# Dense build, softmax and pair pass of a graph kernel: scaled copies on ScalarE, 440 edge records in the build, other orders

## Chip, cores and metric

One core of a Trainium2 chip runs the whole program. The time is the device time of one execution in microseconds (us); the kernel before took 5842.64 us, the median of 3 runs (5841.92 to 5843.71).

## What is computed

Four residual graph layers over N = 3125 nodes of 64 features and E = 103125 edges sorted by `dst` (33 to a node on average); each takes the layer-normalised, rectified `x`. The change touches the second to fourth.

```
h = relu(layernorm(x)); x = x + gatv2(gelu(gatv2(h, heads=4)), heads=1)
h = relu(layernorm(x))
e = (h @ head_w)[src] + (h @ tail_w)[dst] + rel_w[etype]
a = exp(e - max over dst) / sum over dst
x = x + segment_sum(a * h[src], dst)
h = relu(layernorm(x)); twice: h = h / 2 + segment_sum(h[src] * edge_weight, dst) / 2; x = x + h
h = relu(layernorm(x)); p1 = tanh(h @ pp_W + pp_b)
pair = concat(p1[idx_i], p1[idx_j]) @ pi_W1 + pi_b1          # idx_i = src, idx_j = dst
i1 = einsum("ecb,eb->ec", (pair @ pi_W2).reshape(-1, 64, 8), edge_attr)
x = x + h.at[idx_i].add(tanh(i1 @ ii_W + ii_b))
```

## The kernel before

The program is a row of stages; each has its own buffers and semaphores and ends in a barrier of all engines (`Stage`, L85), so a stage lasts as long as its slowest engine. The stages that matter here, with the start of each in the profile:

- **Slot stage** (`edge_slots`, L3023, from 124 us). The pair pass wants the edges by source, in 98 windows of 32 nodes with room for 9 tiles of 128 edges. This stage ranks the edges and finds the row of each in `edge_rows`. `put_edges` (L213) then moves the records: one *put* is one indirect DMA on POOL's queue for one tile of 125 edges, ten words each; there are 825 (`TILES`). They are independent, need only the slots, and must be there when the pair pass begins (`wait_put`). So they are dealt out by hand over the stages in between, by numbers in the code.
- **Records** (`dense_records`, L1694, from 488 us): POOL puts, then gathers the edges by groups of five destinations once ten DMAs have laid out the lines (`lined`).
- **Build** (`dense_build`, L1816, from 596 us). Two dense matrices are made from one-hot products: one of edge weights, one of relation factors. There are 25 chunks `c` of 25 windows, in groups of five. DVE writes `same` (one-hot of the place), its product with the edge weight into `cell[..., 0, :]`, and `row` (one-hot); POOL writes the product with the relation factor into `cell[..., 1, :]` (L1883), with one or two puts between. PE makes 128x250 sums of two matmuls a window (L1900), ACT copies the two halves of 125 columns out to `full`, in different orders (L1912, L1914), and SP stores two matrices a chunk. The two inputs `own` that DVE reads beside SBUF lie in PSUM.
- **Tables and gather passes** (`node_tables` L552, `heads_pass` L2292, `thirds_pass` L2570; from 1196, 1334, 2475 and 2550 us).
- **Softmax** (`dense_softmax`, L1931, from 3747 us), 25 chunks `c` of 125 destinations. DVE masks (`mask`, L2059), takes the maximum (`find_top`, L2067), PE turns it, DVE makes the shift (`find_shift`: L2072, L2074, L2076, then diag L2080), PE widens it, DVE adds it (L2085), ACT takes the exponential (L2051), POOL multiplies by the relation factors (L1984) and does `SOFT_PUTS` puts, and PE aggregates 25 tiles (L2022). The tiles lie last in `share` and `term`, so PE reads its moving operand in steps of 25 words.
- **GCN** (`dense_gcn`, L2126, from 4194 us): two layers over the dense edge weights, loaded chunk by chunk; its POOL does puts only. Then `slot_tables` (L3202, from 4439 us).
- **Pair pass** (`slot_pairs`, L3241, from 4531 us), 98 windows of three iterations `k`, each of three tiles of 128 edges. POOL gathers the far rows of a tile (L3343, nine a window, at most four windows ahead of PE's `features`). PE's order in an iteration is `features`, `turn_back` of the iteration two before, `turn_edges` of the next, three `replicate`, `contract` of the one before, `aggregate` of the one two before, and the fourth `replicate`: there are three PSUM banks for `rep`, so the fourth waits until DVE's first product has freed one:

```
                    if k < KS:
                        replicate(k, range(3))
                    if 1 <= k <= KS:
                        contract(k - 1)
                    if k >= 2:
                        aggregate(k - 2)
                    if k < KS:
                        replicate(k, range(3, 4))
```

DVE makes `z` (four products an iteration, L3531) and per window the one-hots and the basis split in three; ACT copies between PSUM and SBUF. SP stores the sums by node in four cuts and loads them in another layout; `finish_slots` (L3564) adds them.

## Time and profile before

| | us |
|---|---|
| median of 3 runs | 5842.64 |
| the profiled execution | 5843.02 |
| its span, first to last instruction | 5841.1 |
| PE busy | 4431.9 (76%) |
| DVE busy | 3089.2 (53%) |
| ACT busy | 1797.8 (31%) |
| POOL busy | 4094.0 (70%) |
| mean granted TensorE clock | 0.82 of full |

PE is TensorE's matmul side, DVE VectorE, ACT ScalarE, POOL GpSimd, SP SyncE. Shares over the whole span say little here, as the stages have different limits; a window by stage says more. In a row of windows the columns are start and end, length, then for PE, PE's weight loads, DVE, ACT and POOL the busy us and the number of instructions, the granted TensorE clock (1.00 is 2.4 GHz, 0.50 is 1.2 GHz), the busy share of the 16 DMA engines and the GB/s moved. "issue" is idle time in which an engine waited for nothing that the profile shows. "A <- B" after an idle time names what ended it. An fp32 matmul shows as two instructions, an fp32 transpose as one.

### The profile page before, as it was taken

The numbers are of one execution on the slowest core, as the hardware profiler recorded it, in microseconds if no ns is written. First come the engines' busy times: TensorE is split into PE (matmuls) and PEld (weight loads), VectorE is DVE, ScalarE is ACT, GpSimd is POOL, SyncE is SP. The second block draws the span as 40 slices with busy tenths as digits, with TensorE's granted clock in tenths as the row PEclk, the third lists the DMA queues.
The fourth block names the chain that finished last, engine by engine and source line by source line (L and its number), as shares of the span: only waits on it lengthen the run. The fifth ranks groups of instructions, "written<-read, shape, count | busy, mean of one in ns | idle before, by whom it ended". The sixth has DMA issues, their size and how long they took to land. (4 is left out here: it accounts for less than half of the span.)

```text
span 5841.1 us, 107329 instructions
## 1 busy us (share of the span) xinstructions
PE 4431.9 (76%) x41206; PEld 2970.7 (51%) x41206; DVE 3089.2 (53%) x6008; ACT 1797.8 (31%) x4764; POOL 4094.0 (70%) x3669
## 2 busy tenths in 40 slices
PE   1930899937888888837777777488675899999997
PEld 1930788824555555512222222266574566666665
DVE  4940999924666666512222222488411666666665
ACT  0000444423444444411111111121101444444443
POOL 0676899867777777577777777188770777777773
PEclk9975999958999999955555555588796999999999
DMA  3101334334555555332232322133393221212111
GB/s 75 28 5 35 117 139 152 134 83 124 138 138 138 138 138 137 96 57 52 54 64 52 64 54 62 55 102 103 136 383 99 57 57 53 56 53 55 53 54 39
DMA packets 327063, 529.55 MB, mean 91 GB/s; under 512 B 195966, under 2 KB 226748, under 8 KB 310406
## 3 DMA queue, kind: packets, MB, share of 16 engines
q1 hardware_dynamic: 196663, 308.81, 16.5%
q0 software_dynamic: 128512, 213.37, 16.3%
q8 instruction: 327, 5.36, 0.4%
q14 instruction: 175, 1.43, 0.1%
q10 hardware_dynamic: 1386, 0.58, 0.0%
HBM read 411.46 MB, written 110.39 MB: 89 GB/s over the span
## 5 line engine op out<-in xcount | busy, mean ns | idle before, releaser
L216 POOL DMA_INDIRECT edge_rows<-edge_rec,slot x825 | 1013.6, 1229 | 354.8 <-issue 242.0
L3343 POOL DMA_INDIRECT slot_far<-far_rows,slot_rec x882 | 894.8, 1014 | 426.6 <-issue 246.7
L2656 POOL DMA_INDIRECT one_src_rows<-one_rows,win_src x882 | 859.2, 974 | 275.9 <-issue 268.6
L2356 POOL DMA_INDIRECT head_src_rows<-head_rows,win_src x882 | 839.6, 952 | 272.1 <-issue 256.4
L3531 DVE TENSOR_TENSOR slot_z<-slot_ps_rep,slot_hid 128x384 f32<-128x384 f32 x1176 | 601.1, 553 | 421.6 <-PE slot_ps_rep L3386 421.6
L1900 PE MATMUL dense_ps_made<-dense_cell,dense_row 128*128 128x250 f32 x2500 | 548.1, 377 | 24.9 <-POOL dense_cell L1883 15.6
L2376 PE MATMUL head_ps_m<-ident,head_src_rows 128*128 128x128 f32 x1764 | 355.8, 288 | 227.6 <-DMA head_src_rows<-head_rows,win_src 225.2
L1900 PEld LDWEIGHTS dense_ps_made<-dense_cell,dense_row 128*128 128x128 f32 x2500 | 468.7, 190 | 104.1 <-ACT dense_full L1914 36.0
L2507 DVE TENSOR_TENSOR head_pos<-head_ps_m,head_small 128x384 f32<-128x384 f32 x588 | 300.5, 553 | 360.3 <-ACT head_small L2455 347.2
L3397 PE MATMUL slot_ps_y<-slot_z,w_z 128*64 128x192 f32 x4704 | 448.5, 333 | 0.2 <-DVE slot_z L3531 0.2
L2675 PE MATMUL one_ps_m<-ident,one_src_rows 128*128 128x128 f32 x294 | 139.4, 474 | 368.7 <-DMA one_src_rows<-one_rows,win_src 368.7
L2376 PEld LDWEIGHTS head_ps_m<-ident,head_src_rows 128*128 128x128 f32 x1764 | 253.1, 143 | 300.1 <-DMA head_src_rows<-head_rows,win_src 273.9
L2778 DVE TENSOR_TENSOR one_pos<-one_ps_m,one_small 128x384 f32<-128x384 f32 x98 | 54.7, 558 | 642.5 <-ACT one_small L2743 642.5
L2455 ACT ACTIVATE head_small<-head_ps_m 128x384 f32<-128x384 f32 x588 | 254.6, 484 | 404.8 <-PE head_ps_m L2378 404.7
L3397 PEld LDWEIGHTS slot_ps_y<-slot_z,w_z 128*64 128x64 f32 x4704 | 312.5, 137 | 84.6 <-issue 50.9
L2378 PE MATMUL head_ps_m<-head_spread,head_xr 96*128 96x128 bf16 x1764 | 324.8, 223 | 0.0
L1883 POOL TENSOR_TENSOR dense_cell<-dense_same,dense_weight 128x1250 f32<-128x1250 f32 x125 | 285.2, 2281 | 21.5 <-DVE dense_same L1859 18.3
L2022 PE MATMUL soft_ps_flat<-soft_share,soft_aug 125*65 125x125 f32 x1250 | 287.9, 406 | 2.2 <-POOL soft_share L1984 2.2
L1912 ACT COPY dense_full<-dense_ps_made 128x125 f32<-128x125 f32 x625 | 173.9, 278 | 321.2 <-PE dense_ps_made L1900 321.2
L2675 PEld LDWEIGHTS one_ps_m<-ident,one_src_rows 128*128 128x128 f32 x294 | 53.8, 183 | 418.7 <-DMA one_src_rows<-one_rows,win_src 395.6
L2389 PE MATMUL head_ps_e<-head_pos,att_wide 128*64 128x384 f32 x1176 | 260.0, 521 | 0.0
L2022 PEld LDWEIGHTS soft_ps_flat<-soft_share,soft_aug 125*65 125x65 f32 x1250 | 217.3, 176 | 63.3 <-POOL soft_share L1984 2.3
(353 smaller groups left out, 9339.3 us busy)
## 6 DMA issues: line engine op xcount, KB each, us to landing
gcn_share<-dense_ew SPq DMA_DIRECT2D x50, 1562.5 KB, 15.4
dense_ew<-dense_full SPq DMA_DIRECT2D x25, 1562.5 KB, 5.6
dense_rel<-dense_full SPq DMA_DIRECT2D x25, 1562.5 KB, 9.5
soft_share<-dense_rel SPq DMA_DIRECT2D x25, 1562.5 KB, 6.6
head_rel_b<-win_rel SPq DMA_DIRECT2D x98, 288.0 KB
one_rel_b<-win_rel SPq DMA_DIRECT2D x98, 288.0 KB, 3.5
head_src_rows<-head_rows,win_src POOLq DMA_INDIRECT x882
one_src_rows<-one_rows,win_src POOLq DMA_INDIRECT x882
```

Source lines behind the costliest of these rows:

```text
L216: pool.indirect_dma_start(self.edge_rows, bass.IndirectOffsetOnAxis(ap=self.slot[:, t:t + 1], axis=0), self.edge_rec[:, t, :], None, bound ...
L1883: pool.tensor_tensor(cell[n % SLOTS][:, :, :, 1, :], same[:, n % 2, :, :, :], weight[:, c % 2, :, g * WN:(g + 1) * WN].unsqueeze(3).to_bro ...
L1900: mm = pe.matmul(made[w], row[r][:, half, w, :], cell[r][:, half, w, :, :], start=(half == 0), stop=(half == 1))
L2022: mm = pe.matmul(flat_ps[c % 2], aug[:, t, :], share[0:ET, c % RINGS, :, t], start=(t == 0), stop=(t == NT - 1))
L2356: pool.indirect_dma_start(src_rows[:, s, t, :], None, rows, bass.IndirectOffsetOnAxis(ap=core.win_src[:, w, t:t + 1], axis=0)).then_inc(ro ...
L2376: pe.matmul(to, src_rows[:, r, t, 1 + c * (P + 1):(c + 1) * (P + 1)], core.ident[:, :], start=True, stop=False, is_transpose=True)
L2378: mm = pe.matmul(to, xr[:, s, c * P:(c + 1) * P], spread[0:96, s, t * P:(t + 1) * P], start=False, stop=True)
L2507: last = v.tensor_tensor(pos[:, k % 2, c, :], m_ps[k % 2][c], small[:, k % 2, c, :], ALU.max)
L2656: pool.indirect_dma_start(src_rows[:, s, t, :], None, core.one_rows[t % GROUPS % 2], bass.IndirectOffsetOnAxis(ap=core.win_src[:, w, t:t + ...
L3343: pool.indirect_dma_start(far[:, s, t, :], None, core.far_rows, bass.IndirectOffsetOnAxis(ap=rec[:, w % RECS, t, 0:1], axis=0)).then_inc(r ...
L3397: mm = pe.matmul(y_ps[a_ * D:(a_ + 1) * D, :], core.w_z[:, c, :], of[:, a_], start=(c == 0), stop=(c == 3))
L3531: v.tensor_tensor(z[:, k % 2, r, :], rep[(4 * k + r) % 3], hid[:, k % 2, :], ALU.mult).then_inc(z_set, 1)
```

## The change

Puts per stage: slot 200 to 148, records 25 to 0, build 188 to 440, first table 85 to 70, second table 45 to 30, softmax 150 to 25, GCN 130 to 60, the p1 stage of `slot_tables` 2 to 10 (what is left of 10 asked for, before), its table 0 to 42 (all that remain).

In the build the product with the relation factor is made on ACT, as copies scaled by a column (`weigh`, two per window, for the group ahead of the one PE is at), and the two copies out become one, with both matrices in the order of tiles first. POOL only puts. In the softmax `share` and `term` lie tiles first; the two one-column `tensor_tensor` of `find_shift` become `tensor_scalar` with a column as the scalar; the aggregation is cut in two halves, the second done one iteration later, ahead of `widen_shift`. In the pair pass `rep` has four banks and the four `replicate` stand together, `turn_ps` shares a bank with `y_ps`; the 384 columns of an iteration lie in halves of 192 so that `contract` reads 192 contiguous ones and `turn_back` is three matmuls for six, two of them transposes; `aggregate` sums the three tiles of an iteration into three strips of 32 partitions of `out_ps`, and the three partial sums are stored, loaded and added apart.

```diff
-SOFT_PUTS = 6
+SOFT_PUTS = 1
+BUILD_PUTS = 440
...
-                core.put_edges(pool, 25)
...
-                for n in range(NT * GROUPS):
-                    c, g = n // GROUPS, n % GROUPS
-                    shape = [P, 2, WN, CELLS]
-                    pool.wait_ge(same_set, n + 1)
-                    if n >= SLOTS:
-                        pool.wait_ge(summed, (n - SLOTS + 1) * WN)
-                    pool.tensor_tensor(cell[n % SLOTS][:, :, :, 1, :], same[:, n % 2, :, :, :],
-                                       weight[:, c % 2, :, g * WN:(g + 1) * WN].unsqueeze(3).to_broadcast(shape),
-                                       ALU.mult).then_inc(shared, 1)
-                    core.put_edges(pool, 2 - n % 2)
+                core.put_edges(pool, BUILD_PUTS)
...
             @block.scalar
             def _(act):
+                def weigh(s, n, g, w):
+                    for half in range(2):
+                        mul = act.activation(cell[n % SLOTS][:, half, w, 1, :], same[:, n % 2, half, w, :], ACT.Copy,
+                                             scale=weight[:, s, half, g * WN + w:g * WN + w + 1])
+                    return mul
-                    for i in range(NT):
-                        if i == 0 and (not isinstance(c, int) or c >= 2):
+                    for g in range(GROUPS):
+                        last = isinstance(c, int) and c == NT - 1 and g == GROUPS - 1
+                        if g == 0 and (not isinstance(c, int) or c >= 2):
-                        act.wait_ge(summed, c * NT + i + 1)
-                        act.copy(full[:, s, 0, :].rearrange("p (l d) -> p l d", d=ET)[:, :, i * WN:(i + 1) * WN],
-                                 made[i % WN][:, 0:CELLS].rearrange("p (d l) -> p l d", d=WN))
-                        act.copy(full[:, s, 1, i * CELLS:(i + 1) * CELLS], made[i % WN][:, CELLS:2 * CELLS]
-                                 ).then_inc(moved, 1)
+                        if not last:
+                            act.wait_ge(same_set, c * GROUPS + (g + 2))
+                        for w in range(WN):
+                            i = g * WN + w
+                            if not last:
+                                mul = weigh(s if g + 1 < GROUPS else 1 - s, m * GROUPS + g + 1, (g + 1) % GROUPS, w)
+                                if w == WN - 1:
+                                    mul.then_inc(shared, 1)
+                            act.wait_ge(summed, c * NT + i + 1)
+                            act.copy(full[:, s, :, :].rearrange("p f (l d) -> p f l d", d=ET)[:, :, :, i * WN:(i + 1) * WN],
+                                     made[w][:, :].rearrange("p (f d l) -> p f l d", f=2, d=WN)).then_inc(moved, 1)
+                act.wait_ge(same_set, 1)
+                for w in range(WN):
+                    mul = weigh(0, 0, 0, w)
+                mul.then_inc(shared, 1)
...
-    RINGS, TERMS = 4, 3
+    RINGS, TERMS, MIDDLE = 4, 3, NT // 2 + 1
-        share = st.sb("share", [P, RINGS, ET, NT])
-        term = st.sb("term", [ET, TERMS, ET, NT])
+        share = st.sb("share", [P, RINGS, NT, ET])
+        term = st.sb("term", [ET, TERMS, NT, ET])
...
-                def aggregate(c):
+                def aggregate(c, tiles):
-                    for t in range(NT):
-                        mm = pe.matmul(flat_ps[c % 2], aug[:, t, :], share[0:ET, c % RINGS, :, t], start=(t == 0),
+                    for t in tiles:
+                        mm = pe.matmul(flat_ps[c % 2], aug[:, t, :], share[0:ET, c % RINGS, t, :], start=(t == 0),
-                    mm.then_inc(summed, 1)
+                    if t == NT - 1:
+                        mm.then_inc(summed, 1)
...
-                for c in range(NT + 2):
+                for c in range(NT + 3):
+                    if 2 <= c <= NT + 1:
+                        aggregate(c - 2, range(MIDDLE, NT))
+                    if c < NT:
-                    if c >= 2:
-                        turn_out(c - 2)
+                    if c >= 3:
+                        turn_out(c - 3)
-                        aggregate(c - 1)
+                        aggregate(c - 1, range(MIDDLE))
...
-                                           reach.unsqueeze(1).to_broadcast([ET, ET, NT]), ALU.mult, ALU.min
+                                           reach.unsqueeze(2).to_broadcast([ET, NT, ET]), ALU.mult, ALU.min
-                    v.tensor_reduce(top[:, c % 2, :], term[:, c % TERMS, :, :], AX_X, ALU.max).then_inc(topped, 1)
+                    v.tensor_reduce(top[:, c % 2, :], term[:, c % TERMS, :, :].rearrange("p l d -> p d l"), AX_X, ALU.max).then_inc(topped, 1)
-                    v.tensor_tensor(best[:, b], best[:, b], ends[:, c, 1:2], ALU.add).then_inc(based, 1)
+                    v.tensor_scalar(best[:, b], best[:, b], ends[:, c, 1:2], None, ALU.add).then_inc(based, 1)
-                    v.tensor_tensor(shift[:, b], ends[:, c, 1:2], best[:, b], ALU.subtract).then_inc(shift_set, 1)
+                    v.tensor_scalar(shift[:, b], best[:, b], ends[:, c, 1:2], -1.0, ALU.subtract, ALU.mult
+                                    ).then_inc(shift_set, 1)
-                                    shift_ps[c % 2].unsqueeze(2).to_broadcast([ET, ET, NT]), ALU.add
+                                    shift_ps[c % 2].unsqueeze(1).to_broadcast([ET, NT, ET]), ALU.add
...
-                core.put_edges(pool, 130)
+                core.put_edges(pool, 60)
-                    lambda pool: core.put_edges(pool, 85))
+                    lambda pool: core.put_edges(pool, 70))
-                    lambda pool: core.put_edges(pool, 45))
+                    lambda pool: core.put_edges(pool, 30))
-                        core.put_edges(pool, 50)
+                        core.put_edges(pool, 37)
...
+        y = st.sb("y", [SIDE, GWINS, D])
+        rep = [st.bank(f"rep{r}")[:, 0:GC] for r in range(4)]
-        y_ps = st.bank("y")[:, 0:GG * D]
-        turn_ps = st.bank("turn")[:, 0:GG * D].rearrange("p (i c) -> p i c", i=GG)
-        out_ps = st.bank("out")[0:GW, 0:D]
+        y_bank = st.bank("y")
+        y_ps = y_bank[:, 0:GG * D]
+        turn_ps = y_bank[:, GG * D:2 * GG * D].rearrange("p (i c) -> p i c", i=GG)
...
+        HALF = GC // 2
+        def tile(x, i):
+            if i == GG - 1:
+                return x.rearrange("p (a e) -> p a e", a=2)[:, :, P:HALF]
+            return x[:, i * HALF:i * HALF + P]
+        def like(x, i):
+            return x.rearrange("p (a e) -> p a e", a=2) if i == GG - 1 else x
...
-                    sp.dma_start(core.slot_out.rearrange("(w j) c -> j w c", j=GW)[:, lo:hi, :], y[:, lo:hi, :]
-                                 ).then_inc(stored, 16)
+                    for i in range(GROUPS):
+                        sp.dma_start(core.slot_out[i].rearrange("(w j) c -> j w c", j=GW)[:, lo:hi, :],
+                                     y[i * GW:(i + 1) * GW, lo:hi, :]).then_inc(stored, 16)
...
-                def replicate(k, rs):
-                    for r in rs:
-                        n = 4 * k + r
-                        if n >= 3:
-                            pe.wait_ge(z_set, n - 2)
-                        pe.matmul(rep[n % 3], pick[r * GW:(r + 1) * GW, :], bas[r * GW:(r + 1) * GW, k % 2, :], start=True,
+                def replicate(k):
+                    for r in range(4):
+                        if k >= 1:
+                            pe.wait_ge(z_set, 4 * (k - 1) + r + 1)
+                        pe.matmul(rep[r], pick[r * GW:(r + 1) * GW, :], bas[r * GW:(r + 1) * GW, k % 2, :], start=True,
...
-                        pe.wait_ge(i2t_set, k)
+                        pe.wait_ge(i2_set, k)
-                        of = z[:, k % 2, c, :].rearrange("p (i a e) -> p a i e", i=GG, a=2)
-                            mm = pe.matmul(y_ps[a_ * D:(a_ + 1) * D, :], core.w_z[:, c, :], of[:, a_], start=(c == 0),
-                                           stop=(c == 3))
+                            mm = pe.matmul(y_ps[a_ * D:(a_ + 1) * D, :], core.w_z[:, c, :],
+                                           z[:, k % 2, c, a_ * HALF:(a_ + 1) * HALF], start=(c == 0), stop=(c == 3))
...
-                    if k >= 1:
-                        pe.wait_ge(i2_set, k)
-                    for i in range(GG):
-                        for a_ in range(2):
-                            rows = slice(a_ * D, (a_ + 1) * D)
-                            mm = pe.matmul(turn_ps[rows, i, :], i2t[rows, k % 2, i * D:(i + 1) * D], core.ident[rows, rows],
-                                           start=True, stop=True)
-                    mm.then_inc(turned, 1)
+                    pe.matmul(turn_ps[:, 0:2, :].rearrange("p i c -> p (i c)"), i2t[:, k % 2, 0:P], core.ident[:, :], start=True,
+                              stop=True, is_transpose=True)
+                    pe.matmul(turn_ps[0:D, 2, :], i2t[0:D, k % 2, P:HALF], core.ident[0:D, 0:D], start=True, stop=True,
+                              is_transpose=True)
+                    pe.matmul(turn_ps[D:P, 2, :], i2t[D:P, k % 2, P:HALF], core.ident[D:P, D:P], start=True, stop=True
+                              ).then_inc(turned, 1)
...
-                        mm = pe.matmul(out_ps, hot[:, w % 2, t, :], i2[:, k % 2, i, :], start=(t == 0), stop=(t == GTILES - 1))
+                        mm = pe.matmul(out_ps[i * GW:(i + 1) * GW, :], hot[:, w % 2, t, :], i2[:, k % 2, i, :],
+                                       start=(g == 0), stop=(g == GROUPS - 1))
...
-                        replicate(k, range(3))
+                        replicate(k)
-                    if k < KS:
-                        replicate(k, range(3, 4))
...
-                v.tensor_tensor(core.x[:, :, :], core.x[:, :, :], got[:, :, :], ALU.add).then_inc(step, 1)
-                v.wait_ge(step, 2)
+                for g in range(GROUPS):
+                    v.tensor_tensor(core.x[:, :, :], core.x[:, :, :], got[:, g, :, :], ALU.add).then_inc(step, 1)
+                    v.wait_ge(step, g + 2)
```

POOL's order at the build, before. The first row is the entry to the stage; this pattern goes on for 125 groups:

```order
L1875 UNCONDITIONAL_BRANCH
L1883 ISA
L1883 TENSOR_TENSOR dense_cell<-dense_same,dense_weight 128x10x125
L216 DMA edge_rows<-edge_rec,slot 112896x10 x2
L1883 TENSOR_TENSOR dense_cell<-dense_same,dense_weight 128x10x125
L216 DMA edge_rows<-edge_rec,slot 112896x10
L1883 TENSOR_TENSOR dense_cell<-dense_same,dense_weight 128x10x125
```

And now, from the same entry to the puts of the first table (L217 is `put_edges`):

```order
L1875 UNCONDITIONAL_BRANCH
L217 DMA edge_rows<-edge_rec,slot 112896x10 x440
L1845 UNCONDITIONAL_BRANCH
L111 ISA x2
L617 UNCONDITIONAL_BRANCH
L2922 MEMSET tab_win_row 125x25x3
L622 MEMSET tab_win_part 125x3x512
L217 DMA edge_rows<-edge_rec,slot 112896x10 x70
```

The products have left POOL, and 440 puts stand in one run between the entry and the exit of the stage.

PE's order in the pair pass, one iteration from the three `replicate` on, before:

```order
L3386 MATMUL slot_ps_rep<-slot_bas,slot_pick 128x384 x3
L3397 MATMUL slot_ps_y<-slot_z,w_z 64x192 x8
L3424 MATMUL slot_ps_out<-slot_i,slot_hot 32x64 x3
L3386 MATMUL slot_ps_rep<-slot_bas,slot_pick 128x384
L3375 MATMUL slot_ps_h<-ident,slot_far 128x128
L3377 MATMUL slot_ps_h<-slot_spread,slot_near 128x128
L3375 MATMUL slot_ps_h<-ident,slot_far 128x128
L3377 MATMUL slot_ps_h<-slot_spread,slot_near 128x128
L3375 MATMUL slot_ps_h<-ident,slot_far 128x128
L3377 MATMUL slot_ps_h<-slot_spread,slot_near 128x128
L3410 MATMUL slot_ps_turn<-ident,slot_i2t 64x64 x6
L3359 MATMUL slot_ps_tr<-identb,slot_hot 96x128
```

And now, from the four `replicate` on (`slot_ps_y` in L3434 to L3438 is the bank that `turn_ps` shares):

```order
L3416 MATMUL slot_ps_rep<-slot_bas,slot_pick 128x384 x4
L3426 MATMUL slot_ps_y<-slot_z,w_z 64x192 x8
L3451 MATMUL slot_ps_out<-slot_i,slot_hot 32x64 x3
L3405 MATMUL slot_ps_h<-ident,slot_far 128x128
L3407 MATMUL slot_ps_h<-slot_spread,slot_near 128x128
L3405 MATMUL slot_ps_h<-ident,slot_far 128x128
L3407 MATMUL slot_ps_h<-slot_spread,slot_near 128x128
L3405 MATMUL slot_ps_h<-ident,slot_far 128x2x64
L3407 MATMUL slot_ps_h<-slot_spread,slot_near 128x2x64
L3434 MATMUL slot_ps_y<-ident,slot_i2t 128x128
L3436 MATMUL slot_ps_y<-ident,slot_i2t 64x64
L3438 MATMUL slot_ps_y<-ident,slot_i2t 64x64
```

The lone `replicate` behind the aggregation has joined the others, and the six matmuls of `turn_back` are three; the last tile of each kind is now written in two pieces of 64 columns.

## Rows read from the trace of the kernel before

**Rows 1.** Windows by stage: stretch, length, busy (instructions) of each engine, PEclk, DMA, GB/s.

```profile
353.00:488.00 135.00, 0.00 (x0) 0.00 (x0) 0.00 (x0) 0.00 (x0) 104.59 (x86) 0.50 0.09 4
596.00:1169.00 573.00, 548.12 (x2500) 468.71 (x2500) 550.15 (x425) 267.99 (x1250) 518.34 (x313) 0.99 0.39 137
1196.00:1334.00 138.00, 41.87 (x100) 30.26 (x100) 19.03 (x50) 25.40 (x100) 108.86 (x87) 0.51 0.34 65
1334.00:2460.00 1126.00, 961.55 (x12936) 581.40 (x12936) 706.29 (x1667) 536.17 (x1177) 839.61 (x882) 0.98 0.51 136
2550.00:3700.00 1150.00, 835.67 (x4214) 326.97 (x4214) 250.90 (x589) 192.39 (x393) 859.22 (x882) 0.51 0.26 56
4194.00:4421.00 227.00, 171.46 (x2526) 162.94 (x2526) 24.58 (x126) 6.87 (x26) 158.16 (x130) 0.89 0.94 358
4439.00:4531.00 92.00, 49.79 (x164) 37.37 (x164) 9.38 (x51) 20.27 (x108) 2.85 (x3) 0.52 0.31 46
4531.00:5815.00 1284.00, 1201.61 (x14700) 848.57 (x14700) 844.84 (x1971) 609.22 (x1470) 894.79 (x882) 0.99 0.20 53
```

**Rows 2.** Page, part 5, the puts; timeline of SP and POOL in the records stage.

```profile
L216 POOL DMA_INDIRECT edge_rows<-edge_rec,slot x825 | 1013.6, 1229 | 354.8 <-issue 242.0
...
498.60 4.23 SPq L1741 DMA_DIRECT2D rel_line<-rec_nat  x1
...
529.84 1.24 POOL L1753 DMA_INDIRECT rec_ends<-src_line,win_at  x1 [0.31 <-issue]
```

**Rows 3.** Windows at the end of the first and of the second table stage.

```profile
1312.00:1334.00 22.00, 0.00 (x0) 0.00 (x0) 0.00 (x0) 0.00 (x0) 15.56 (x13) 0.50 0.10 5
...
2544.00:2549.00 5.00, 0.00 (x0) 0.00 (x0) 0.00 (x0) 0.00 (x0) 0.00 (x0) 0.50 0.41 30
```

**Rows 4.** Page, part 5, the build; timeline of ACT behind it.

```profile
L1900 PE MATMUL dense_ps_made<-dense_cell,dense_row 128*128 128x250 f32 x2500 | 548.1, 377 | 24.9 <-POOL dense_cell L1883 15.6
...
L1912 ACT COPY dense_full<-dense_ps_made 128x125 f32<-128x125 f32 x625 | 173.9, 278 | 321.2 <-PE dense_ps_made L1900 321.2
...
1178.40 1.28 ACT L533 ACT_TABLE_LOAD   x1 [9.88 <-PEq L110]
```

**Rows 5.** One line, L1851 in the build: durations in ns, first and last start.

```profile
L1851 DVE COPY dense_weight<-rec x25: 177/486/1790, 596.4 to 1140.3; 128x50 f32 x18, 128x50 f32<-128x50 f32 x7
```

**Rows 6.** Timeline of one cycle of the softmax: start, us, engine, instruction.

```profile
3944.86 6.81 POOL L1984 TENSOR_TENSOR soft_share<-soft_share,soft_term 125x3125 f32<-125x3125 f32 x1
...
3949.36 2.33 DVE L2074 TENSOR_TENSOR soft_best<-soft_best,soft_ends 125x1 f32<-125x1 f32 x1
...
3951.93 0.29 DVE L2080 TENSOR_SCALAR soft_diag<-ident,soft_shift 125x125 f32<-125x125 f32 x1
...
3953.09 3.41 DVE L2085 TENSOR_TENSOR soft_term<-soft_term,soft_ps_shift 125x3125 f32<-125x3125 f32 x1 [0.22 <-PE soft_ps_shift L2012]
...
3956.53 2.81 ACT L2051 ACTIVATE soft_term<-soft_term 125x3125 f32<-125x3125 f32 x1 [7.34 <-DVE soft_term L2085]
...
3960.74 6.82 POOL L1984 TENSOR_TENSOR soft_share<-soft_share,soft_term 125x3125 f32<-125x3125 f32 x1
```

**Rows 7.** One line, L1647 in the window stage: min/median/max ns.

```profile
L1647 DVE TENSOR_SCALAR win_ends<-win_last_b,win_node x8: 640/642/651, 56.4 to 67.6; 125x825 f32<-125x825 int32 x8
```

**Rows 8.** Timeline of PE over one iteration of the pair pass.

```profile
5002.42 0.33 PE L3386 MATMUL slot_ps_rep<-slot_bas,slot_pick 32*128 32x384 bf16 x1
...
5003.34 0.56 PE L3410 MATMUL slot_ps_turn<-ident,slot_i2t 64*64 64x64 f32 x12
...
5006.02 0.52 PE L3424 MATMUL slot_ps_out<-slot_i,slot_hot 128*32 128x64 f32 x6
...
5006.48 0.33 PE L3386 MATMUL slot_ps_rep<-slot_bas,slot_pick 32*128 32x384 bf16 x1
```

**Rows 9.** Timeline of PE in the head pass.

```profile
2005.28 0.55 PE L2417 MATMUL head_ps_out<-head_src_rows,head_back 128*32 128x65 f32 x24
```

**Rows 10.** One line, L3343, within 4533 to 4766 us.

```profile
L3343 POOL DMA_INDIRECT slot_far<-far_rows,slot_rec x181: 941/947/1687, 4533.0 to 4765.2; - x181
```

37 lines of the change are left out of this document (19 added, 18 removed).

## Prediction

> **What bounds the kernel now.** The stages follow one another behind barriers, so I read a table of windows by stage first, then inside each stage the timeline of the engine that ends it. The table [rows 1] shows a different limit in each. From 353 to 488 us only POOL works: the 200 puts (one put is one indirect DMA that writes 125 edge records) of the slot stage are still being issued. In the build (596 to 1169) PE is busy 548.12 of 573 us. Both big gather passes (1334 to 2460, 2550 to 3700) go at POOL's pace, 882 gathers in about 1126 and 1150 us; the first has TensorE at 0.98 of full clock (2.4 GHz), the second at 0.51 (1.2 GHz). The softmax stage turns on a cycle through POOL. The GCN stage has its DMA engines at 0.94. The pair pass (4531 to 5815) has PE busy 1201.61 of 1284 us.
>
> The price of a put is the ratio I use most: POOL is busy 1013.6 us in 825 puts and pauses 242.0 us at "issue" between them, so 1.52 us each, back to back [rows 2].
>
> **The change, part by part.** The sum goes against the profiled execution's own time, 5843.0 us (median of the runs 5842.6).
>
> *Puts moved.* The numbers of puts become: slot stage 200 to 148, records 25 to 0, build 188 to 440, first table 85 to 70, second table 45 to 30, softmax 150 to 25, GCN 130 to 60, the stage of p1 2 to 10, the last table 0 to 42; 825 both times.
> - Slot stage: its last 135 us are puts alone [rows 1], so 52 x 1.52 = **-79**.
> - Records: POOL's gathers at 529.84 follow the 25 puts, and would otherwise wait for the line stores, whose last issue runs from 498.60 to 502.8 and needs some us to land [rows 2]. I take 507: **-23** (bounds -15 and -27).
> - Build, the one place that grows: 440 x 1.52 = 670 us of POOL with no other POOL work, in a stage that lasted 573. The first put can go 2 us after the stage begins, near 598, so the last ends near 1267.5 and the next stage begins 3 us later, at 1270.5. Before, it began at 1178.4, 10 us after the last copy [rows 4]: **+92**. Is anything slower than 5.36 us a group of five windows (670 / 125)? PE has 548.12 / 125 = 4.4 us of matmuls. ACT now scales ten pieces of 125 columns per group and copies five of 250. A copy of 125 columns takes 0.278 us [rows 4], and the exponential of 3125 columns 2.81 [rows 6], so a column costs at most 0.9 ns and a copy of 250 about 0.39; with no overlap at all that is 10 x 0.28 + 5 x 0.39 = 4.8 us. Both fit under the puts. The new wait here is PE's: `shared` now comes from ACT's last two scaled copies for the next group, behind its copy of the fourth window, so PE and all its queue may start each group some tenths late; there is 0.9 us a group of room. If puts go at the first table stage's pace (108.86 us busy, mostly 85 puts, about 1.26 each plus 0.3 [rows 1]), add 18; less than 1.52 is not seen anywhere.
> - First table: puts end it, near 1331, while the stores fade at 1312 (5 GB/s after it) [rows 3]. The 70 puts end near 1308, so the stores end the stage: **-19**.
> - Second table: the stores still move 30 GB/s after the 45 puts have ended [rows 3], so fewer puts give **-1** at most -5.
> - GCN: the loads hold the DMA engines at 0.94 [rows 1]; 70 puts fewer leave a little bandwidth, **-2** (bounds 0 and -5).
> - p1: its 10 puts take 15 us in a stage of 10: **+8**. The last table's 42 take 64 us beside stores that fill the rest of the window from 4439 to 4531 [rows 1]: 0; if that cover were gone, up to +10.
>
> *Softmax.* The cycle [rows 6]: POOL's product of 3125 columns starts at 3944.86 and ends at 3951.67. DVE's add of one column (L2074), begun at 3949.36, takes 2.33 us and ends with it. Then come diag at 3951.93, PE's widening, the pass of 3.41 us at 3953.09, the exponential from 3956.53 to 3959.34, and POOL's next product at 3960.74, because its six puts last until then. So the period is 15.9 us: 9.1 of puts (6 x 1.52) and 6.8 of product. With one put a chunk POOL is free at once, and the next product waits for the exponential, 7.66 us after the last product's end, 7.76 with the hand-over, against 9.1: a period shorter by 1.3 us.
>
> Does the swap of L2074 and L2076 to tensor_scalar take the wait away too? I say no, since diag, next in the chain and unchanged, comes under the same wait. A plain one-source copy, L1851 in the build, needs 0.177 us alone and up to 1.790 where a POOL product is under way [rows 5]. Diag is a one-source form with a pointer scalar. The same form over 825 columns takes 0.642 us [rows 7], 0.78 ns a column all in, where the pass at 3953.09 needs 3.41 for 3125 columns [rows 6], 1.09: it goes faster than such a pass can. I read that as a copy's fast path, and a copy waits. So 24 x 1.3 = 31, and 3 at the tail, where PE's last aggregation reads contiguous columns: **-34**. PE is off this chain: its aggregation now runs in two halves, and reads steps of one in place of 25. The transposed reduce of find_top (L2067) may cost more by its step; DVE needs about 12 of 14.1 us a chunk, so 2 us more stays hidden, and doubled to 6.8 it would cost 30.
>
> *Pair pass.* PE's iteration is 4.06 us from one lone replicate to the next, with the pieces back to back [rows 8]; a window is three of them and some waits, 1284 / 98 = 13.1 us [rows 1]. Removed: the lone fourth replicate (5002.42 to 5002.68) goes beside the other three, about 0.2; the aggregation (5006.02 to 5006.48, 0.46) now puts its three matmuls into three column strips. The head pass does 24 such in 0.48 us over four strips [rows 9], 20 ns each, so I take 0.2 and save 0.26. Turning back (0.56 from 5003.34 on) becomes three matmuls for six, two of them transposes in one pass: 0.2. Together 0.66 an iteration, 2.0 a window: PE at 11 us a window or a little less, as part of the waits was for DVE's split of the basis, which now comes sooner. Then POOL is the bound. Early in this pass, while its ring had room, it did 180 gathers from 4533.0 to 4765.2 [rows 10], 1.29 us each, 11.6 a window. So 98 x 11.6 = 1138, 2 to start and 17 for the last window's iterations: 1157 for 1284, **-127**. PE has to save 1.5 us a window for it and saves 2.0 or more. The new wait is that of `contract` for ACT's copy of what was turned back (`i2_set` for `i2t_set`, as the two share a bank); the contraction, the aggregation and the next features stand behind it. `turn_edges` and four replicates lie between the turning and it, about as long as that copy takes, so I cost it at 0, and at 0.2 an iteration if they don't cover it, which the room just bears. On SP's queue each of the three cuts within the pass puts four more DMAs ahead of the loads of records; those run windows ahead of POOL once PE is the faster, so 0, and 3 x 3 us without that lead. The bounds are 0 (nothing overlaps) and -127, since POOL's pace is a floor. Cutting each store and load of the sums into three costs 1.5 at the end, and the last stage two more adds over 1600 columns, 1.8 us each: **+5**.
>
> Sum: -79 - 23 + 92 - 19 - 1 - 2 + 8 - 34 - 127 + 5 = -180; 5843 - 180 = 5663, and by the median too 5663.
>
> **Rivals.** (1) *The softmax wait goes.* If diag and the two small steps run beside the product, the period falls to DVE's own work, about 11.9 us (three passes and 1.7 of small steps), 2.2 less for 24 chunks, which saves 53 more, less some 10 for PE at 1.2 GHz: 5620. For it: diag never met a product, so the wait is inferred; against: rows 5 and 7. The Trainium skill, "SBUF — State Buffer", section "Who interferes with whom", says that a VectorE instruction with at most one SBUF input, outside the two-port modes, does not contend with GpSimd; by that rule, if this form is outside those modes, this rival's 5620 is the time. 15%.
> (2) *PE stays the bound of the pair pass.* If the three strips don't run together and turning back costs the same, only 0.2 an iteration goes: 12.5 us a window, 98 x 0.9 = 88 more, 5751. For it: K is 128 here and the three matmuls differ in both operands; against: row 9, where the same holds. 10%. Half of it (one of the two fails) is 5707: 7%.
> (3) *Slower than before: TensorE's clock falls in the pair pass.* With POOL as the bound PE waits in each window. The third pass is such, PE busy 835.67 of 1150 at 0.51 [rows 1]. At 1.2 GHz PE's window of 11 becomes some 20 us or more, 98 x 8.4 = 820 more, so 6480. It decides from 22% of the windows on, where 180 is used up. Against it: the head pass, at POOL's pace too and busy 961.55 of 1126, holds 0.98, and PE would be busy 10.5 to 11 of 11.6 here. The Trainium skill, "TensorE: Matmul & The Clock Gate", part 1, puts it that the throttled state is the default and activity lifts it; by that rule and the busy share the clock stays up. 3%.
> (4) *The build's puts are not 1.52 us apart*, or ACT's chain leaves PE above 5.36 a group: 18 to 40 more, 5680 to 5703. 8%.
>
> **How the numbers follow.** The forecast case has 57%, the rivals 15, 17, 3 and 8. The predicted time is the likeliest case's, 5663. The range takes in rival 1, rival 4 and half of rival 2, 5615 to 5720; outside are the full rival 2 and rival 3. Under 0.2% (12 us) a measurement could hardly tell this kernel from the one before; no case lies there but mixtures of several misses, 1%. Faster 96%, slower 3%.
>
> **What would show it.** In the changed kernel's profile: the build's window about 670 us with POOL's puts end to end and PE idle in its last 90 us; products 14 to 14.6 us apart and diag lasting up to the product's end; gathers 1.29 us apart over the whole pair pass, PE at full clock; the second table unchanged. Wrong would be: products 12 us apart, PE's waits in the pair pass not ending on gathered rows, TensorE at 0.5 after 4600, or a build over 690 us.

## The result, and the profile of the changed kernel

The changed kernel takes 5669.59 us, the median of 4 runs (5666.3 to 5675.12), beside 5842.28 for the kernel before on the same chip: a ratio of 0.9709, 95% interval 0.9697 to 0.9721. Forecast were 5663 us and a range of 5615 to 5720. The profiled execution took 5675.12 us, with a span of 5673.3.

The forecast is near, but its terms are not all: the softmax missed by 36 us one way, GCN, the pair pass and small terms together by 24 the other way, so it is in part luck that the sum fits. And the pair pass came out near its number by another limit than the one forecast. First the windows by stage, from each stage's first instruction to the next stage's (columns as in [rows 1]): slot stage, build, first table, head pass, softmax, GCN, p1, last table, pair pass.

```profile
123.68:408.60 284.92, 211.89 (x1925) 200.06 (x1925) 219.29 (x600) 8.56 (x3) 180.20 (x150) 0.89 0.22 35
...
491.47:1163.78 672.31, 566.74 (x2500) 468.21 (x2500) 547.84 (x425) 546.33 (x1876) 531.06 (x440) 0.95 0.41 124
...
1181.93:1300.63 118.70, 41.96 (x100) 30.09 (x100) 19.01 (x51) 25.33 (x100) 90.27 (x72) 0.51 0.38 75
1300.63:2426.50 1125.87, 961.81 (x12936) 581.56 (x12936) 704.18 (x1667) 534.97 (x1177) 837.44 (x882) 0.98 0.51 136
...
3710.21:4146.67 436.46, 233.26 (x1453) 223.95 (x1453) 357.21 (x280) 77.88 (x51) 189.66 (x52) 0.69 0.26 93
4158.78:4374.54 215.76, 165.24 (x2526) 156.72 (x2526) 24.51 (x126) 6.84 (x26) 72.40 (x60) 0.92 0.94 374
4392.60:4410.80 18.20, 10.15 (x14) 2.59 (x14) 0.00 (x0) 5.57 (x8) 12.07 (x10) 0.52 0.08 5
4410.80:4496.20 85.40, 41.06 (x150) 35.11 (x150) 9.36 (x51) 14.67 (x100) 51.15 (x43) 0.50 0.41 53
4496.20:5648.19 1151.99, 1080.26 (x12348) 764.60 (x12348) 820.69 (x1971) 608.47 (x1470) 850.94 (x882) 0.98 0.23 62
```

Against the same windows of before (364.64 us for the slot stage, 434.84 for the softmax, 1290.04 for the pair pass, and so on) that makes:

| part | forecast | measured |
|---|---|---|
| slot stage | -79 | -79.7 |
| records | -23 | -25.2 |
| build | +92 | +90.1 |
| first table | -19 | -18.9 |
| second table | -1 | -3.0 |
| **softmax** | **-34** | **+1.6** |
| **GCN** | **-2** | **-11.1** |
| p1, last table | +8, 0 | +7.9, +4.2 |
| **pair pass** with its stores | **-127 + 1.5** | **-138.0** |
| final adds | +3.6 | +3.7 |

The second table's -3.0 says little: with the same 30 puts its stage takes 72.8 to 80.0 us in the changed kernel and the runs below.

**Softmax.** One cycle on the timeline (start, us, engine, instruction), to be set beside [rows 6]:

```profile
3896.77 6.81 POOL L1994 TENSOR_TENSOR soft_share<-soft_share,soft_term 125x3125 f32<-125x3125 f32 x1 [7.80 <-ACT soft_term L2065]
3899.67 3.40 DVE L2073 SCALAR_TENSOR_TENSOR soft_term<-soft_share,soft_ps_first 125x3125 f32<-125x3125 f32 x1
...
3900.17 5.11 PE L2032 MATMUL soft_ps_flat<-soft_share,soft_aug 125*65 125x125 f32 x24
...
3903.30 0.21 DVE L2088 TENSOR_SCALAR soft_best<-soft_best,soft_ends 125x1 f32<-125x1 f32 x1
3903.55 0.21 DVE L2090 TENSOR_SCALAR soft_shift<-soft_best,soft_ends 125x1 f32<-125x1 f32 x1
...
3903.80 0.29 DVE L2095 TENSOR_SCALAR soft_diag<-ident,soft_shift 125x125 f32<-125x125 f32 x1
...
3905.59 0.16 DVE L2108 TENSOR_SCALAR has_edges<-soft_ps_out 125x1 f32<-125x1 f32 x1 [1.51 <-PE soft_ps_out L2041]
...
3906.26 3.40 DVE L2100 TENSOR_TENSOR soft_term<-soft_term,soft_ps_shift 125x3125 f32<-125x3125 f32 x1
3909.57 6.00 DVE L2081 TENSOR_REDUCE soft_top<-soft_term 125x125 f32<-125x3125 f32 x1
3909.69 2.81 ACT L2065 ACTIVATE soft_term<-soft_term 125x3125 f32<-125x3125 f32 x1 [4.11 <-DVE soft_term L2100]
3912.59 6.81 POOL L1994 TENSOR_TENSOR soft_share<-soft_share,soft_term 125x3125 f32<-125x3125 f32 x1 [7.57 <-ACT soft_term L2065]
```

The product is 15.8 us after the last (15.4 on average over the stage), not 14.1, and POOL waits 7.6 of them. The reduce of `find_top` takes 6.00 us where its contiguous form took 3.40. From one mask to the next DVE has 14.3 us of work, 12.8 of it in three passes, and one gap, 1.51 us here and 0.6 in the shorter cycles: before `take_out` it waits for PE, which has first to end the second half of an aggregation (until 3905.28, 5.11 us here and 4.06 in the next cycle), then widens, then turns. And diag starts at 3903.80, 0.22 us after the product has ended: DVE is so late that the wait I had argued about hardly occurs.

**Pair pass.** PE and DVE around the start of a window's records (two pieces of the timeline):

```profile
5001.39 0.33 PE L3405 MATMUL slot_ps_h<-ident,slot_far 128*128 128x128 f32 x1
...
5001.96 0.28 PE L3434 MATMUL slot_ps_y<-ident,slot_i2t 128*128 128x128 f32 x1
5002.17 0.24 PE L3436 MATMUL slot_ps_y<-ident,slot_i2t 64*64 64x64 f32 x1
5002.34 0.33 PE L3438 MATMUL slot_ps_y<-ident,slot_i2t 64*64 64x64 f32 x2
5003.13 0.23 PE L3389 MATMUL slot_ps_tr<-identb,slot_hot 128*96 128x128 bf16 x1 [0.46 <-issue]
...
5003.84 1.52 PE L3426 MATMUL slot_ps_y<-slot_z,w_z 128*64 128x192 f32 x16
5005.29 0.31 PE L3451 MATMUL slot_ps_out<-slot_i,slot_hot 128*32 128x64 f32 x6
5005.53 0.33 PE L3405 MATMUL slot_ps_h<-ident,slot_far 128*128 128x128 f32 x1
...
5009.17 0.33 PE L3405 MATMUL slot_ps_h<-ident,slot_far 128*128 128x128 f32 x1
...
5002.81 0.21 DVE L3548 CAST slot_split<-slot_rest 128x72 bf16<-128x72 f32 x1
```

From 5005.53 to 5009.17 an iteration of PE is 3.64 us (4.06 before). But the first row of an iteration stands at 5001.39, and from there to 5005.53 are 4.14: `turn_edges` waits until 5003.13 for the last of DVE's five steps that split the basis, which ends at 5003.02. A window is 3.64 + 3.64 + 4.13 = 11.42 us, for 12.91 before. POOL's gathers are 1.249 us apart, one in nine 1.43, which is 11.42 a window as well. From these rows alone one can't tell which of the two sets the pace. TensorE's clock held, 0.98.

**Build.** ACT's scaled copies (mean of one 400 ns) and its copies out, and then two rows of the timeline of one group:

```profile
L1891 PE MATMUL dense_ps_made<-dense_cell,dense_row 128*128 128x250 f32 x2500 | 566.7, 382 | 55.0 <-ACT dense_cell L1901 55.0
...
L1901 ACT ACTIVATE dense_cell<-dense_same,dense_weight 128x125 f32<-128x125 f32 x1250 | 431.2, 400 | 24.9 <-DVE dense_same L1859 20.1 <-issue 4.8
L1919 ACT COPY dense_full<-dense_ps_made 128x250 f32<-128x250 f32 x625 | 242.9, 389 | 66.8 <-PE dense_ps_made L1891 56.8
...
801.13 0.69 ACT L1901 ACTIVATE dense_cell<-dense_same,dense_weight 128x125 f32<-128x125 f32 x2
...
801.95 4.27 PE L1891 MATMUL dense_ps_made<-dense_cell,dense_row 128*128 128x250 f32 x19 [0.29 <-ACT dense_cell L1901]
```

A scaled copy's record is 400 ns long, but the next one starts 0.29 to 0.30 us after it, so two take 0.69 us and not 0.80; over the stage ACT is busy 546.33 us, 4.37 a group. PE waits 55 us for the scaled copies, 6 of them before its first matmul. From its first matmul to its last (496.46 to 1112.10) are 616 us, 4.93 a group, and it is done 48 us before the last put.

### The profile page after: what moved, and what is told of

It is laid out like the page before. It is cut to its first block and busy times, and to the rows that moved or that the text cites. A ratio compares the mean times of both kernels' runs of the same rounds, so it can differ in the third digit from the quotient of the medians.

```text
span 5673.3 us, 102842 instructions
## 1 busy us (share of the span) xinstructions
PE 4223.4 (74%) x38854; PEld 2845.6 (50%) x38854; DVE 3090.7 (54%) x6010; ACT 2073.5 (37%) x5389; POOL 3750.6 (66%) x3544
## 5 line engine op out<-in xcount | busy, mean ns | idle before, releaser
L217 POOL DMA_INDIRECT edge_rows<-edge_rec,slot x825 | 1002.3, 1215 | 488.7 <-issue 345.2
L3373 POOL DMA_INDIRECT slot_far<-far_rows,slot_rec x882 | 850.9, 965 | 291.9 <-issue 268.5
L3557 DVE TENSOR_TENSOR slot_z<-slot_ps_rep,slot_hid 128x384 f32<-128x384 f32 x1176 | 573.2, 549 | 302.4 <-PE slot_ps_rep L3416 302.4
L1891 PE MATMUL dense_ps_made<-dense_cell,dense_row 128*128 128x250 f32 x2500 | 566.7, 382 | 55.0 <-ACT dense_cell L1901 55.0
L1901 ACT ACTIVATE dense_cell<-dense_same,dense_weight 128x125 f32<-128x125 f32 x1250 | 431.2, 400 | 24.9 <-DVE dense_same L1859 20.1
L1994 POOL TENSOR_TENSOR soft_share<-soft_share,soft_term 125x3125 f32<-125x3125 f32 x25 | 156.9, 6278 | 231.1 <-ACT soft_term L2065 231.1
L2757 ACT ACTIVATE one_small<-one_ps_m 128x384 f32<-128x384 f32 x98 | 48.0, 490 | 632.1 <-PE one_ps_m L2696 632.1
L1919 ACT COPY dense_full<-dense_ps_made 128x250 f32<-128x250 f32 x625 | 242.9, 389 | 66.8 <-PE dense_ps_made L1891 56.8
```

What stands on the lines that cost most here:

```text
L217: pool.indirect_dma_start(self.edge_rows, bass.IndirectOffsetOnAxis(ap=self.slot[:, t:t + 1], axis=0), self.edge_rec[:, t, :], None, bound ...
L1891: mm = pe.matmul(made[w], row[r][:, half, w, :], cell[r][:, half, w, :, :], start=(half == 0), stop=(half == 1))
L1901: mul = act.activation(cell[n % SLOTS][:, half, w, 1, :], same[:, n % 2, half, w, :], ACT.Copy, scale=weight[:, s, half, g * WN + w:g * WN ...
L3373: pool.indirect_dma_start(far[:, s, t, :], None, core.far_rows, bass.IndirectOffsetOnAxis(ap=rec[:, w % RECS, t, 0:1], axis=0)).then_inc(r ...
L3557: v.tensor_tensor(z[:, k % 2, r, :], rep[r], hid[:, k % 2, :], ALU.mult).then_inc(z_set, 1)
```

## The experiments

Each kernel is the changed one with the edit shown. Ratios are to the kernel before on the same chip, with intervals of about 0.0016 to either side; the changed kernel has 0.9709.

### The price of the strided maximum, and who waits for the product

Theory A: the reduce's step made DVE the bound, and diag would wait. Theory B (the first rival of the prediction): nothing small waits any more.

```diff
# s_flat_reduce
-v.tensor_reduce(top[...], term[:, c % TERMS, :, :].rearrange("p l d -> p d l"), AX_X, ALU.max)
+v.tensor_reduce(top[...], term[:, c % TERMS, :, :].rearrange("p l d -> p (l d)").rearrange("p (d l) -> p d l", l=NT), AX_X, ALU.max)
```

> Leaves out part of the computation: the maximum in find_top is taken over 25 neighbouring words instead of over the 25 tiles, so it is of other elements; everything else of the softmax stays. Theory A (the reduce's step of 125 words costs 6.01 us for 3.40 and makes DVE the bound; diag still waits for POOL's product): the reduce falls to 3.4 us, diag (L2095) now meets the product and lasts until its end, products start 14.0 to 14.6 us apart, the stage falls from 436.5 to 404 to 412 us, the run by 25 to 33 us. Theory B (nothing in find_shift waits for POOL any more; DVE alone is the bound): the same reduce, diag 0.29 us throughout, products 12.2 to 12.7 apart, the stage 370 to 380 us, the run 57 to 67 us less.

```diff
# s_flat_tt: s_flat_reduce, and
-v.tensor_scalar(best[:, b], best[:, b], ends[:, c, 1:2], None, ALU.add)
+v.tensor_tensor(best[:, b], best[:, b], ends[:, c, 1:2], ALU.add)
-v.tensor_scalar(shift[:, b], best[:, b], ends[:, c, 1:2], -1.0, ALU.subtract, ALU.mult)
+v.tensor_tensor(shift[:, b], ends[:, c, 1:2], best[:, b], ALU.subtract)
```

> As the run before (the maximum of other elements), and the two one-column steps of find_shift are tensor_tensor again. Theory A (one wait until the product's end, whichever instruction meets it first): L2088 now takes that wait and diag is short, products stay 14.0 to 14.6 us apart, the time is that of the run before within 3 us. Theory B (the swap to tensor_scalar is what takes the wait away): products 14.2 or more apart here against 12.2 to 12.7 there, so 40 us or more slower than the run before.

```diff
# s_flat_diag_act: s_flat_reduce, and ahead of the exponential on ACT
-v.tensor_scalar(diag[:, c % 2, :], core.ident[0:ET, 0:ET], shift[:, b], None, ALU.mult).then_inc(diag_set, 1)
+act.activation(diag[:, c % 2, :], core.ident[0:ET, 0:ET], ACT.Copy, scale=shift[:, c % 2:c % 2 + 1]).then_inc(diag_set, 1)
```

> As the first run (the maximum of other elements), with tensor_scalar, and the diag matrix is made on ACT as a scaled copy. Theory A (diag was the instruction that waited for POOL's product): nothing small waits now, products 12.2 to 12.8 us apart, the stage 370 to 382 us, 25 to 40 us faster than the first run. Theory B (no wait there in the first run either): no change or, by ACT's longer instruction (0.26 to 0.40 us for 0.29), 0 to 5 us slower than the first run.

| kernel | ratio | softmax stage, us | products apart |
|---|---|---|---|
| changed | 0.9709 | 436.5 | 15.4 |
| s_flat_reduce | 0.9644 | 399.6 | 13.4 and 14.5 |
| s_flat_tt | 0.9668 | 410.4 | 13.9 to 15.3 |
| s_flat_diag_act | 0.9621 | 383.5 | 13.3 on average |

In s_flat_reduce the reduce takes 3.40 us, and diag meets the product in every chunk that has one beside it:

```profile
3908.92 6.80 POOL L1994 TENSOR_TENSOR soft_share<-soft_share,soft_term 125x3125 f32<-125x3125 f32 x1 [6.26 <-ACT soft_term L2065]
...
3912.86 0.21 DVE L2088 TENSOR_SCALAR soft_best<-soft_best,soft_ends 125x1 f32<-125x1 f32 x1
3913.11 0.21 DVE L2090 TENSOR_SCALAR soft_shift<-soft_best,soft_ends 125x1 f32<-125x1 f32 x1
3913.36 2.44 DVE L2095 TENSOR_SCALAR soft_diag<-ident,soft_shift 125x125 f32<-125x125 f32 x1
```

Diag ends at 3915.80, 0.08 us after the product's end at 3915.72, and so in 24 of 24 chunks; the two one-column steps pass under the product in 0.21 us each. The stage is 36.9 us shorter than the changed kernel's, 35.2 shorter than before: the forecast's 34. This is A, 4 us below the least I gave for it, and refutes B's 370 to 380. In s_flat_tt the one-column `tensor_tensor` takes the wait:

```profile
3919.25 2.87 DVE L2088 TENSOR_TENSOR soft_best<-soft_best,soft_ends 125x1 f32<-125x1 f32 x1
```

There the stage is 10.8 us longer, not "within 3" as I had written under A, and not B's 40 either. The wait is the same, but now the second step and diag come behind the product's end and not beside it, 0.45 us or more a chunk. So the swap to `tensor_scalar` moves the wait two instructions on, and is worth those two. The third run takes the last waiting instruction off DVE: 16.1 us less than s_flat_reduce, which shows again that diag was it, though fewer than the 25 us I had expected. Its rows have diag at ACT behind the copy `flat`, which waits for PE's second half of the aggregation:

```profile
3933.46 0.21 DVE L2095 TENSOR_SCALAR soft_shift<-soft_best,soft_ends 125x1 f32<-125x1 f32 x1
...
3934.99 0.26 ACT L2062 COPY soft_flat<-soft_ps_flat 65x125 f32<-65x125 f32 x1 [5.80 <-PE soft_ps_flat L2032]
3935.14 0.40 ACT L2067 ACTIVATE soft_diag<-ident,soft_shift 125x125 f32<-125x125 f32 x1
```

Diag starts 1.5 us after the shift is there, so about that much of the gain goes each time. DVE has only 11.3 us of work a chunk left in this run and waits for no product, and the products are still 13.3 us apart; by these rows the rest is PE's part of the chain.

The Trainium skill, "SBUF — State Buffer", section "Who interferes with whom", lets VectorE and GpSimd block each other where an instruction of VectorE has two SBUF inputs or runs in a two-port mode, and names `tensor_scalar` as one that can enter it; "VectorE: DVE Perf Modes", section "Mode 2×_2P — use both read ports for one tensor", ties that mode to a non-unit dimension that can be split. By these rules diag (125 columns) waits and the same form over one column doesn't, and the trace agrees: 2.44 against 0.21 us.

### Is it any step?

```diff
# s_pad128
-term = st.sb("term", [ET, TERMS, NT, ET])
+term = st.sb("term", [ET, TERMS, NT, P])[:, :, :, 0:ET]
```

> The changed kernel with the softmax's term tile padded to rows of 128 words, so that find_top reads in steps of 512 bytes for 500. Theory A (the reduce pays for any step beyond neighbouring words): 6.0 us as before, the stage stays at 436 us. Theory B (it pays for this step alone): the reduce near 3.4, DVE is no longer the bound, the stage 400 us as in s_flat_reduce. The product on POOL, whose 5.71 or 6.81 us alternate with the pair of buffers, may change with the distance of its operands.

```profile
L2081 DVE TENSOR_REDUCE soft_top<-soft_term x25: 5375/5509/5521, 3748.1 to 4104.9; 125x125 f32<-125x3125 f32 x25
```

Neither of the two: the reduce takes 5.51 us (6.01 with steps of 500 bytes, 3.40 contiguous), and the stage 422.6, 13.9 less, at a ratio of 0.9688. Most of the price belongs to the step as such, half a microsecond of it to this step. The product on POOL, which was 5.71 or 6.81 us by turns of six chunks, in the kernel before as well, takes 6.25 in all 25. The same page on SBUF, section "Door 1: The DMA port swizzle", states that accesses which leave a 16-byte line each time pay a penalty. The direction agrees, 6.01 for 3.40; the difference between 500 and 512 bytes is this case's alone.

### The puts: what ends a stage, and what a put costs elsewhere

```diff
# p_soft4_build365
-SOFT_PUTS = 1
-BUILD_PUTS = 440
+SOFT_PUTS = 4
+BUILD_PUTS = 365
# g_gcn102 (the last table is left with none of its 42)
-core.put_edges(pool, 60)
+core.put_edges(pool, 102)
```

> Only numbers of puts change: softmax four a chunk for one, build 365 for 440. Theory A (a put costs 1.52 us only where POOL ends the stage): the build becomes bound by PE and ACT, which ended 48 us before the puts, so its window falls from 672 to 621 to 626 us; in the softmax POOL waits 7.6 us for the exponential between products, four puts take 6.1, so the stage stays at 436 to 439 us; the run falls by 44 to 50 us. Theory B (the puts' DMA traffic or POOL's ring disturbs what runs beside them wherever they are): the softmax grows by 10 us or more, and the run gains under 40 us.

> Only numbers of puts change: GCN 102 for 60, the last table none for 42. Theory A (a put's traffic takes time from the DMA engines that the GCN stage is bound by, 11 us for the 70 puts fewer): the GCN stage grows by 6 to 7 us, the table stage before the pair pass falls by about 4, the run 0 to 4 us slower. Theory B (GCN's 11 us came from something else, as the order in which the build writes the edge weights): the GCN stage stays within 2 us, the run 2 to 5 us faster.

p_soft4_build365 has 0.9637, about 42 us less than the changed kernel by the ratios. The windows of its build and its softmax:

```profile
490.17:1121.22 631.05, 566.71 (x2500) 468.16 (x2500) 547.54 (x425) 546.94 (x1875) 440.61 (x365) 0.98 0.42 131
3670.73:4104.49 433.76, 229.36 (x1453) 219.42 (x1453) 357.28 (x280) 77.90 (x51) 280.28 (x127) 0.70 0.29 94
```

Its build lasts 631.1 us for 672.3 and is ended by PE, whose last matmul ends at 1110.87, 65 us after the last put; I had written 621 to 626, as I forgot the last copies, the stores and the barrier, some 10 us behind it. Its softmax, with four puts a chunk, lasts 433.8 us, 2.7 less than with one. So 75 puts cost nothing there, and 41 us where they were. Theory B falls.

g_gcn102 has 0.9708. The windows are those of its GCN and its last table stage:

```profile
4164.61:4387.72 223.11, 168.34 (x2526) 159.85 (x2526) 24.56 (x126) 6.84 (x26) 123.20 (x102) 0.90 0.94 363
4423.50:4504.77 81.27, 41.06 (x150) 35.11 (x150) 9.29 (x50) 14.68 (x100) 0.41 (x1) 0.50 0.35 52
```

42 puts more lengthen GCN by 7.3 us, 0.17 each, as the 70 fewer had shortened it by 11.1, 0.16 each; the DMA engines stay at 0.94 while the GB/s go from 374 to 363. The last table is 4.1 us shorter without its 42, 0.10 each on average. Not every put there has that price: with 8 of them (c_puts_early below) the stage takes 81.3 us as with none. Its DMA share is 0.35 to 0.41, and what makes the 42 cost 4.1 us was not tried. A put thus costs 1.52 us where POOL ends the stage, 0.16 to 0.17 in GCN with its DMA engines at 0.94, 0.10 or nothing beside the stores of the last table, and nothing in the softmax, where POOL idles.

### What bounds the pair pass

```diff
# q_g8 (and PE's wait for a window's rows counts 8 tiles from the fifth window on)
-for t in range(GTILES):
+for t in range(GTILES if w < AHEAD else GTILES - 1):
# q_g8_turn6: q_g8, and turn_back as
+for a_ in range(2):
+    rows = slice(a_ * D, (a_ + 1) * D)
+    for j in range(GG):
+        mm = pe.matmul(turn_ps[rows, j, :], i2t[rows, k % 2, j * D:(j + 1) * D], core.ident[rows, rows], start=True, stop=True)
# q_g8_strip1: q_g8, and (out_ps set to zero at the start)
-mm = pe.matmul(out_ps[i * GW:(i + 1) * GW, :], hot[:, w % 2, t, :], i2[:, k % 2, i, :], start=(g == 0), stop=(g == GROUPS - 1))
+mm = pe.matmul(out_ps[0:GW, :], hot[:, w % 2, t, :], i2[:, k % 2, i, :], start=(t == 0), stop=(t == GTILES - 1))
```

> Leaves out part of the computation: from the fifth window of the pair pass on the ninth tile's far rows aren't gathered (the tile keeps the rows of an earlier window), so POOL has 8 gathers a window for 9. Theory A (POOL ends the pair pass: 11.42 us a window, PE needs 3 x 3.64 = 10.9): with 8 gathers POOL needs 10.2 and PE becomes the bound at 10.9 to 11.1, the pass falls by 30 to 50 us. Theory B (PE or DVE already ends it at 11.42): no change, within 5 us.

> As q_g8 (a tile not gathered), and turn_back is six 64x64 matmuls again, with the diagonal quarters alone, so that some edges get others' values. PE is the bound in q_g8, so the difference per window is the price of turning back in six pieces. By the prediction (0.56 for 0.2 us an iteration) 1.1 us a window, so 105 us slower than q_g8; by the rival (turning back costs the same) 0 to 10 us slower.

> As q_g8 (a tile not gathered), and the three sums of an iteration go one after the other into one strip of 32 partitions, the other two strips hold zeros. By the prediction (0.46 for 0.2 us an iteration) 0.78 us a window, so 76 us slower than q_g8; by the rival (the three strips don't run together) 0 to 10 us slower.

q_g8 went against my own theory. With a ninth of the gathers gone the window stays at 11.42 us. The pass takes 1150.5 us, 1.5 less than the changed kernel's, and the same as in the six runs above, which leave the pass as it is (1150.4 to 1150.7). POOL was not the bound. That makes its two companions good scales, since PE bounds two of a window's three iterations in them:

| kernel | ratio | PE's iterations, us | window | against q_g8 |
|---|---|---|---|---|
| q_g8 | 0.9706 | 3.64, 3.64, 4.13 | 11.42 | |
| q_g8_turn6 | 0.9745 | 3.76, 3.75, 4.11 | 11.62 | +23 us |
| q_g8_strip1 | 0.9773 | 3.85, 3.85, 4.10 | 11.81 | +37 us |

The three strips save 0.21 us an iteration, near the 0.26 forecast, and do run together. q_g8_turn6 is slower by 0.12 an iteration, not 0.36. But its six pieces are not those of before: there the two halves of 64 rows took turns, here one half does its three and then the other. In the trace of this run they are one row:

```profile
5003.56 0.73 PE L3437 MATMUL slot_ps_y<-ident,slot_i2t 64*64 64x64 f32 x12
```

Before, the same twelve took 0.56 [rows 8]. So the parts of an iteration have to be set beside those of before, in us from the first start of a part to that of the next (medians over the pass):

| part | before | changed | q_g8_turn6 | q_g8_strip1 |
|---|---|---|---|---|
| `features` | 0.66 | 0.57 | 0.66 | 0.57 |
| `turn_back` | 0.50 | 0.64 | 0.66 | 0.64 |
| `turn_edges` | 0.47 | 0.47 | 0.47 | 0.47 |
| `replicate` | 0.27 + 0.27 | 0.27 | 0.27 | 0.27 |
| `contract` | 1.45 | 1.45 | 1.45 | 1.45 |
| `aggregate` | 0.46 | 0.24 | 0.24 | 0.45 |

The 0.42 that an iteration became shorter are 0.26 of the lone replicate and 0.21 of the strips. Turning back in three pieces saved nothing: with `features` ahead of it, 1.21 us for 1.16. How much of the 0.12 of q_g8_turn6 is due to the order of its pieces was not tried. Only the third iteration kept its length, 4.1, in all three: something else sets it. The rows above name it, the split. So I moved that.

```diff
# r_early (r_g8_early: with q_g8's edit as well); before the loop also make_hot3(1)
-                    if w + 1 < GWINS:
-                        (make_hot3, split_basis, make_hot)[g](w + 1)
+                    if g == 2 and w + 2 < GWINS:
+                        make_hot3(w + 2)
+                    if g < 2 and w + 1 < GWINS:
+                        (split_basis, make_hot)[g](w + 1)
```

> The changed kernel with one thing moved in the pair pass: DVE splits the basis after the first weighing of a window, an iteration sooner, and makes the one-hots of 96 columns two windows ahead, after the third. q_g8 showed the same 11.42 us a window with 8 gathers as with 9, so POOL's pace does not bound the pass; two PE iterations take 3.64 and the third 4.13. Theory A (the third is set by a chain: weighing, split, PE's turn_edges, replicate, weighing; POOL's own floor lies just below, 11.25 to 11.4): no wait for the split is left, the window falls to 11.25 to 11.4 and ends on gathered rows, the run 2 to 17 us faster. Theory B (POOL's floor is 11.42 as it is now): no change within 2 us. Theory C (POOL's floor is well below): the window falls to 10.9, 45 to 50 us faster.

> As r_early, and from the fifth window on the ninth tile's far rows aren't gathered (left out). If the chain through the split made the third iteration longer, all three now take 3.64 and the window 10.9 to 11.0: the pair pass 40 to 50 us shorter than q_g8's 1140. If something else (ACT's copies, the weighing itself) holds the third iteration, it stays at 11.4.

r_g8_early has 0.9626 for 0.9706 of q_g8: its window is 10.92 us with all iterations at 3.64, and the pass 46.7 us shorter. The pass in q_g8 and in r_g8_early:

```profile
4504.15:5654.64 1150.49, 1078.45 (x12348) 763.83 (x12348) 822.24 (x1971) 609.69 (x1470) 786.50 (x788) 0.99 0.23 57
4503.08:5606.89 1103.81, 1074.16 (x12348) 762.86 (x12348) 821.55 (x1972) 608.43 (x1470) 772.54 (x788) 0.99 0.24 59
```

The chain of weighing, split, turning, replicate and weighing again is thereby shown to be what held the third iteration. r_early has all nine gathers, 0.969, and its pass, 1142.6 us, is 9.4 us shorter than the changed kernel's and 8 shorter than in those six runs. What PE's `features` (L3405) waited for, first in the changed kernel, then in r_early:

```profile
  DMA slot_far<-far_rows,slot_rec: 20.7, 4
```

```profile
  DMA slot_far<-far_rows,slot_rec: 91.0, 134
```

The counts take in PE's matmuls and its weight loads, so each window that waits counts twice: two windows at the start became 65 to 69 of the 98. The median window is 11.24 us, nine gathers at 1.249. Here POOL is the bound; in the changed kernel it was 0.07 to 0.2 us a window below it.

### A version that beats both

r_early, with puts moved to where they cost nothing:

```diff
# c_puts_early
-SOFT_PUTS = 1
-BUILD_PUTS = 440
+SOFT_PUTS = 5
+BUILD_PUTS = 410
-                        core.put_edges(pool, 37)
+                        core.put_edges(pool, 28)
```

> The candidate: r_early, and the puts dealt out by what each stage has room for: slot stage 112 for 148, build 410 for 440, softmax 125 for 25, last table 8 for 42, the rest as they are. Expected against the changed kernel: slot stage 36 x 1.52 = 55 less, build 41 less (PE and ACT end it, near 631 us), softmax 0 to 3 less, last table 3 less, pair pass as r_early's; together 97 to 116 us less, 5555 to 5575 us where the changed kernel takes 5670. If puts in the softmax cost more than POOL's idle time (the product late by the fifth put), the softmax grows by 10 to 25.

It takes 5576.85 us, a ratio of 0.9533 (0.9517 to 0.9549), beside 5670.84 for r_early on the same chip: 94 us less by numbers of puts alone. The 97 to 116 that I gave are against the changed kernel, which was not run on that chip; by the two ratios it is about 103 less, within them. Its slot stage, build, softmax and pair pass:

```profile
124.56:356.47 231.91, 210.35 (x1925) 197.89 (x1925) 219.36 (x600) 8.59 (x3) 135.47 (x114) 0.99 0.28 42
438.92:1073.40 634.48, 566.92 (x2500) 468.38 (x2500) 547.46 (x425) 546.99 (x1876) 497.83 (x410) 0.97 0.43 131
3623.32:4057.52 434.20, 229.91 (x1453) 220.75 (x1453) 357.29 (x280) 77.90 (x51) 311.36 (x152) 0.70 0.30 94
4402.58:5545.37 1142.79, 1086.96 (x12348) 767.02 (x12348) 820.79 (x1971) 609.87 (x1470) 843.92 (x882) 0.98 0.25 63
```

Against the changed kernel's windows: -53.0, -37.8, -2.3 and -9.2, and the last table 4.1 less. Five puts a chunk in the softmax are free. In the build the 410 puts end 7 us after PE's last matmul, and the stage is 3 us longer than with 365.

## Why the prediction was right, and where it was not

- **Puts.** Slot stage, records, build, first table and p1 stand within 2.2 us of their terms, because in each the last event was read from the stage and the price of 1.52 us was measured. The build is long for the reason given: the puts end it, 48 us after PE (not 90, as a group takes PE 4.93 us and no longer 4.54). Rival 4, puts at another pace or an ACT chain above 5.36 us a group, did not come: the puts are 1.52 us apart, and PE needs 4.93 a group.
- **The scaled copies held, and so did the wait they bring.** I took 0.28 us from the copy of 125 columns out of PSUM. One scaled copy's record is 0.40 us long, but the next starts 0.29 to 0.30 us after it, and ACT's 4.37 us a group lie under the 4.8 that I gave as its bound. The wait of PE for `shared`, "some tenths" a group, came at 0.4 (55 us in 125 groups) and makes PE's 4.93 a group out of 4.53 of matmuls. It was covered by puts with 0.4 us to spare, and shows once they go: 631 us in p_soft4_build365, for 582 before the change (596.2 to 1178.4). The Trainium skill, "ScalarE: Activation LUTs", section "What ACT_TABLE_LOAD costs", gives a fixed part, a part per pointer operand and one per column, from which 125 columns come to about 0.38 us, an estimate, and lets such instructions back to back overlap by about 0.09. The trace agrees with both: 0.40, and 0.29 to 0.30 from start to start.
- **Softmax: the term -34 failed at its last sentence.** "DVE needs about 12 of 14.1 us a chunk, so 2 us more stays hidden": the reduce grew by 2.6, and DVE came to 14.3 and became the bound. "PE is off this chain" failed with it: the half aggregation now stands ahead of the widening, and DVE's gap for it makes 14.9 to 15.8 of the 14.3. That part is read from rows, here and in s_flat_diag_act; no run took it away. The alternative I had priced, +30 if the reduce doubled, is what nearly happened at 1.77 times. I had no row for a strided reduce, and should have let the two ends weigh equally. The rest of the step held: with the reduce contiguous the stage is 35.2 us shorter than before, and diag waits for the product. Rival 1, at 15%, is refuted by s_flat_reduce.
- **GCN: the term -2 was mis-sized**, it is -11.1. I had seen the DMA engines at 0.94 and still given the 70 puts almost nothing. Shown in both directions: 0.16 to 0.17 us a put. The last table's 42 puts, for which I wrote 0, cost +4.2.
- **Pair pass: near the number, by the wrong limit.** "Then POOL is the bound" failed. PE saves 1.49 us a window, not 2.0: 0.42 in each iteration, and 0.23 in what the third iteration takes beyond the other two, 0.49 us now for 0.72. That rest is the wait for the split, which I had expected to shrink. My working had a slip as well: 0.2, 0.26 and 0.36 (turning back, 0.56 to 0.2) add up to 0.82 an iteration and not to 0.66. Measured are 0.26 for the lone replicate, 0.21 for the strips and 0.05 lost for `features` and the turning back together: I had read what six pieces cost in the rows, and had no row for what three would. POOL's floor was also lower than my 11.6 us from the early gathers of before: 11.24 to 11.35 once nothing else binds. That the limit that did hold, 11.42, lies only 0.2 us a window from the one I forecast is luck, and makes the pass 138 us shorter and not 126. My own sign for this, PE's waits in the pair pass not ending on gathered rows, did appear: only two windows, at the start, wait for them. Of rival 2 one half came and one did not: turning back costs no less than before, but the strips do run together. Rival 3, the clock, did not come: PE busy 1080 of 1152 us at 0.98.
- **The sum** was 12 us below the profiled execution. The misses are +36 (softmax), +4 (last table), -9 (GCN), -12 (pair pass), and some -6 of small ones (records, build, second table and the stages between). They cancel in part, which is luck: with the softmax term right, the forecast would have been 24 us too long.

## What to carry to other kernels

Filler work has a price by stage, not one price: read which engine ends each stage, and put the filler where its engine idles; here 94 us lay in such numbers alone, and 8 to 9 in one reordering. When two engines seem to be level, take a piece of work from one of them and look whether the window moves, before any term rests on it. When a layout is changed for one engine, list every other instruction that reads the tile and price its new step from a row or from both ends.

## What the runs showed of the hardware that I had not expected

- A DVE reduce of 125x3125 words takes 3.40 us contiguous, 6.01 in steps of 500 bytes, and 5.51 in steps of 512.
- POOL's product of two tiles of 125x3125 takes 5.71 or 6.81 us by turns of six chunks, with four buffers of one operand and three of the other, the same chunks in every kernel with this spacing; with the second operand's tiles spaced wider it takes 6.25 always. It seems to depend on the distance of the two buffers; that was not tried by itself.
- A `tensor_scalar` with a column as scalar waits for POOL's product over 125 columns and not over one.
